# Score and mask matmuls in four 32-column stripes of the array, operand loads spread over a unit

## The edit

Each score matmul, in both passes, and each mask matmul becomes four instructions of 32 weight columns, each into its own 32 output partitions; their moving operand is the same. The operand loads of units 3 to 7 are issued one after every fourth Score of a unit rather than all at its end. Estimates of the scheduler change, among them the allowance ahead of a Weigh (200 to 10) and how far the maxima run ahead (0.85 to 0.5), so the order of TensorE's work changes too. Products, transposes and the work behind the attention stay.

```diff
@@ -72,7 +72,8 @@
 Project = namedtuple("Project", "tile side m n bank rested copied slot")
 Values = namedtuple("Values", "tile half n bank rested copied")
 FoldSpectral = namedtuple("FoldSpectral", "")
-Operands = namedtuple("Operands", "u scored")
+Operands = namedtuple("Operands", "u scored first count")
+LOADS = 1 + len(TERMS) * (1 + QT)
 PadRow = namedtuple("PadRow", "")
 ClearSums = namedtuple("ClearSums", "")
 Chunk = namedtuple("Chunk", "u qt r heads c width per_bank ring slot before")
@@ -155,7 +156,8 @@
                        h + per == GH)
 
 
-SECOND_PASS = GH * LENGTH * (LENGTH + P) // 2 // P
+STRIPE = 32
+UNIT_COLUMNS = GH * LENGTH * (LENGTH + P) // 2 // P
 
 
 class Attention:
@@ -176,6 +178,7 @@
         self.turned_ring, self.divided_ring, self.sums_at = {}, {}, 0
         self.banks, self.bank_at, self.ring_clear = list(SCORE_BANKS), {}, {}
         self.part, self.part_used = 0, [False] * PLACES
+        self.loads = []
 
 
 
@@ -190,8 +193,7 @@
         return self.ring_at()
 
     def lead(self):
-        total = len(UNITS) * SECOND_PASS * P
-        return SECOND_PASS * P * (1 - 0.85 * self.score_columns / total)
+        return UNIT_COLUMNS * (1 - 0.5 * self.score_columns / (len(UNITS) * UNIT_COLUMNS))
 
     def ring_at(self):
         return self.free.get(self.front.ring_slots[self.front.ring_at % len(self.front.ring_slots)], 0)
@@ -252,7 +254,7 @@
         t, weighed, at = self.sums
         self.sums = None
         self.steps.append(TakeSums(t, weighed, self.divided_ring.get(t - 2, -1) + 1))
-        self.act = max(self.act, at) + 560
+        self.act = max(self.act, at) + 480
         self.sums_at = self.act + self.LAG
         self.to_divide.append((t, self.sums_at))
 
@@ -272,9 +274,11 @@
         self.steps.append(Score(u, qt, kb, q0, heads, n, bank, self.bank_at.get(bank, -1) + 1,
                                 self.ring_clear.pop(bank, 0), kb == 0 and heads[0] == 0, self.part, at))
         self.bank_at[bank] = n
-        self.act = max(self.act, self.pe + self.PE_LAG) + width / 1.4 + 195
+        self.act = max(self.act, self.pe + self.PE_LAG) + width / 1.4 + 112
         self.exped_at[n] = self.act + self.LAG
         self.score_columns += width
+        if self.loads and n % 4 == 0:
+            self.steps.append(self.loads.pop(0))
         if not ends:
             return
         ready, selected = self.act + self.LAG, 0
@@ -287,7 +291,7 @@
         self.to_weigh.append((u, qt, kb, q0, at, self.part, self.n_score, selected, ready))
         if qt == QT - 1 and kb == BPB - 1:
             if u + 3 < len(UNITS):
-                self.steps.append(Operands(u + 3, self.n_score))
+                self.loads = [Operands(u + 3, self.n_score, n, 1) for n in range(LOADS)]
             if u == GROUPS + 1:
                 self.steps.append(Residuals(self.divided_ring[GROUPS * QT - 1] + 1))
 
@@ -302,7 +306,7 @@
         self.steps.append(Weigh(u, qt, u * QT + qt, [b[2:6] for b in blocks], blocks[-1][6], max(b[7] for b in blocks),
                                 first, last))
         self.n_weigh += 1
-        self.pe = max(self.pe, max(b[-1] for b in blocks), self.sums_at if first else 0) + 200
+        self.pe = max(self.pe, max(b[-1] for b in blocks), self.sums_at if first else 0) + 10
         for block in blocks:
             self.pe += 853 * (TILE - block[3]) / TILE
             if block[3] != 2 * P:
@@ -363,18 +367,18 @@
     steps = plan.steps
     for tile in range(TPB):
         take(plan.project_tile(tile), 6)
-    steps += [Operands(0, 0), FoldSpectral(), Operands(1, 0)]
+    steps += [Operands(0, 0, 0, LOADS), FoldSpectral(), Operands(1, 0, 0, LOADS)]
     attention = Attention(plan)
     owed = 0
     attention.chunk()
     for tile in range(TPB, TILES):
         for _ in plan.project_tile(tile):
             owed += PULL_A
-            while attention.max_columns < min(owed, SECOND_PASS * P):
+            while attention.max_columns < min(owed, UNIT_COLUMNS):
                 if attention.to_send and attention.to_send[0][-1] <= attention.pe:
                     attention.send()
                 attention.chunk()
-    steps += [PadRow(), Operands(2, 0), ClearSums()]
+    steps += [PadRow(), Operands(2, 0, 0, LOADS), ClearSums()]
     while attention.step():
         pass
     plan.divided_ring = attention.divided_ring
@@ -866,11 +870,16 @@
             for n, h in enumerate(step.heads):
                 bank = m.bank[MAX_BANKS[step.slot][n // step.per_bank]]
                 o = n % step.per_bank * w
-                mm = pe.matmul(bank[:, o:o + w], m.q_op[slot][:, step.qt, h, step.r * P:(step.r + 1) * P],
-                               m.k_op[slot][:, h, step.c * TILE:step.c * TILE + w], start=True, stop=True)
+
+                for q in range(0, P, STRIPE):
+                    mm = pe.matmul(bank[q:q + STRIPE, o:o + w],
+                                   m.q_op[slot][:, step.qt, h, step.r * P + q:step.r * P + q + STRIPE],
+                                   m.k_op[slot][:, h, step.c * TILE:step.c * TILE + w], start=True, stop=True,
+                                   skip_group_check=True)
                 if step.c == step.qt:
-                    mm = pe.matmul(bank[:, o + w - P:o + w], m.ident_b[:, :], m.masks[:, 1, :],
-                                   start=False, stop=True, skip_group_check=True)
+                    for q in range(0, P, STRIPE):
+                        mm = pe.matmul(bank[q:q + STRIPE, o + w - P:o + w], m.ident_b[:, q:q + STRIPE], m.masks[:, 1, :],
+                                       start=False, stop=True, skip_group_check=True)
             mm.then_inc(s.ring_filled, 1)
 
         elif isinstance(step, SendMaxima):
@@ -896,8 +905,11 @@
             if step.before:
                 pe.wait_ge(s.exped, step.before)
             for n, h in enumerate(step.heads):
-                mm = pe.matmul(m.bank[step.bank][:, n * w:(n + 1) * w], m.k_op[slot][:, h, step.kb * P:(step.kb + 1) * P],
-                               m.q_op[slot][:, step.qt, h, step.q0:TILE], start=True, stop=True)
+                for k in range(0, P, STRIPE):
+                    mm = pe.matmul(m.bank[step.bank][k:k + STRIPE, n * w:(n + 1) * w],
+                                   m.k_op[slot][:, h, step.kb * P + k:step.kb * P + k + STRIPE],
+                                   m.q_op[slot][:, step.qt, h, step.q0:TILE], start=True, stop=True,
+                                   skip_group_check=True)
             mm.then_inc(s.scored, 1)
 
         elif isinstance(step, Weigh):
@@ -929,8 +941,7 @@
 
 
 def operand_bytes(u):
-    loads = [GH + 1 + len(TERMS) * (1 + QT) if i < 3 else 1 + len(TERMS) * (1 + QT) for i in range(u % 3, u + 1, 3)]
-    return 16 * sum(loads)
+    return 16 * (LOADS * (u // 3 + 1) + GH)
 
 
 def tensor_back(nc, m, s, plan, front):
@@ -1847,35 +1858,35 @@
     m_half = g * GH * HD // P
 
     tiles_done = TPB * (b + 1)
-    for side in range(2):
-        sp.wait_ge(s.parts_out[side * KC + m_half], 16 * tiles_done)
-    if u < 3:
-        if u == 1:
-            sp.wait_ge(s.fold_copied, 5)
-        if u == 2:
-            for i in range(4):
-                sp.wait_ge(s.parts_out[i], 16 * TILES)
-            sp.wait_ge(s.v_copied, 2 * TILES)
-            sp.wait_ge(s.pad_row_out, 16)
-        for h in range(GH):
-            sp.dma_start(m.k_op[slot][0:EXTRA, h, :], m.t["c_key_rows"].bitcast(BF16)).then_inc(s.op_in[slot], 16)
-    else:
-        sp.wait_ge(s.scored, operands_free(u))
-    sp.dma_start(m.q_op[slot][0:EXTRA, :, :, :],
-                 m.t["c_query_rows"].bitcast(BF16)[:, g, :, :, :]).then_inc(s.op_in[slot], 16)
-    for i, (q_part, k_part) in enumerate(TERMS):
-        rows = slice(EXTRA + i * HD, EXTRA + (i + 1) * HD)
-        q_src, k_src = (m.split_dram[side, part, g * GH * HD:(g + 1) * GH * HD, b * LENGTH:(b + 1) * LENGTH]
-                        .rearrange("(h r) n -> r h n", h=GH) for side, part in ((0, q_part), (1, k_part)))
-        sp.dma_start(m.k_op[slot][rows, :, :], k_src).then_inc(s.op_in[slot], 16)
-        for qt in range(QT):
+    if step.first == 0:
+        for side in range(2):
+            sp.wait_ge(s.parts_out[side * KC + m_half], 16 * tiles_done)
+        if u < 3:
+            if u == 1:
+                sp.wait_ge(s.fold_copied, 5)
+            if u == 2:
+                for i in range(4):
+                    sp.wait_ge(s.parts_out[i], 16 * TILES)
+                sp.wait_ge(s.v_copied, 2 * TILES)
+                sp.wait_ge(s.pad_row_out, 16)
+            for h in range(GH):
+                sp.dma_start(m.k_op[slot][0:EXTRA, h, :], m.t["c_key_rows"].bitcast(BF16)).then_inc(s.op_in[slot], 16)
+        else:
+            sp.wait_ge(s.scored, step.scored)
+    for n in range(step.first, step.first + step.count):
+        if n == 0:
+            sp.dma_start(m.q_op[slot][0:EXTRA, :, :, :],
+                         m.t["c_query_rows"].bitcast(BF16)[:, g, :, :, :]).then_inc(s.op_in[slot], 16)
+            continue
```

(14 more changed lines are left out.)

## The computation

```python
q, k, v = (proj(q_w), proj(k_w), proj(v_w))          # (2, 16, 2048, 16)
scores = jnp.einsum('bhid,bhjd->bhij', q, k) / scale
scores = scores + alibi[None]
scores = jnp.where(causal[None, None], scores, -jnp.inf)
attn = jax.nn.softmax(scores, axis=-1)
out = jnp.einsum('bhij,bhjd->bhid', attn, v)
...
# then: @ o_w, layer norm, a spectral linear layer, layer norm,
# a channel attention, layer norm, an 8-expert feed-forward, layer norm
```

## Where the time went without the edit

| | before |
|---|---|
| timed, median | 1651.46 us |
| profiled execution, time / span | 1650.46 / 1648.4 us |
| TensorE busy | 1455.5 us (88%) |
| VectorE busy | 1069.8 us (65%) |
| ScalarE busy | 864.8 us (52%) |
| stretch 850 to 1000 us: TensorE / VectorE / ScalarE busy | 148.95 / 123.05 / 106.09 us of 150 |
| weighing (L915) matmul instructions, whole span | 2560 (8 a key block of 4 heads) |
| masks (L872) matmul instructions, whole span | 512 |
| mean granted TensorE clock | 0.946 |

### Profiler output for the unedited kernel

How to read it: one execution, slowest core, us unless ns; L and a number is a source line. 1 busy time by engine, 2 the same in 40 slices (tenths; PEclk the granted TensorE clock), 3 DMA queues, 4 the chain that set the end, 5 groups by cost and what they waited for, 6 DMA issues and landing times. The chain is left out here.

```text
span 1648.4 us, 25377 instructions
## 1 busy us (share of the span) xinstructions
PE 1455.5 (88%) x9140; PEld 810.3 (49%) x9140; DVE 1069.8 (65%) x1985; ACT 864.8 (52%) x1791; POOL 241.0 (15%) x380
## 2 busy tenths in 40 slices
PE   7657579989999899899899999889887739999998
PEld 4434223323333333233333333378665319999997
DVE  2136457867868688678688787065356836677676
ACT  3213256756757567567577676854334614333333
POOL 4112100101100101011001010100011440111111
PEclk9988889999999999999999999999898859999999
DMA  7794720430700703407110000064004144545542
GB/s 233 148 124 123 120 26 1 54 38 2 87 5 7 85 2 45 46 2 79 12 37 1 2 1 1 15 249 163 1 1 153 42 159 177 185 167 184 186 172 87
DMA packets 76311, 132.91 MB, mean 81 GB/s; under 512 B 11938, under 2 KB 62619, under 8 KB 70812
## 3 DMA queue, kind: packets, MB, share of 16 engines
q1 hardware_dynamic: 69612, 120.14, 32.0%
q0 software_dynamic: 3408, 8.43, 1.5%
q10 hardware_dynamic: 3168, 2.72, 0.5%
HBM read 67.77 MB, written 23.11 MB: 55 GB/s over the span
## 5 line engine op out<-in xcount | busy, mean ns | idle before, releaser
L1387 DVE TENSOR_REDUCE part_max<-pair 128x2 f32<-128x1024 f32 (+2 forms) x576 | 648.1, 1163 | 192.2 <-PE pair L869 98.3
L1220 ACT ACTIVATE big<-pair 128x512 f32<-128x512 f32 (+1 forms) x1120 | 571.6, 594 | 296.6 <-PE pair L899 293.4
L899 PE MATMUL pair<-big 128*128 128x512 bf16 (+3 forms) x1280 | 339.7, 350 | 55.1 <-DMA big<-max_t 53.5
L869 PE MATMUL pair<-big 128*128 128x512 bf16 (+3 forms) x1280 | 353.3, 353 | 36.7 <-DMA big<-split_dram 24.6
L915 PE MATMUL pair<-big 128*17 128x512 f32 (+3 forms) x2560 | 290.4, 542 | 3.5 <-POOL big L1758 2.0
L869 PEld LDWEIGHTS pair<-big 128*128 128x128 bf16 x1280 | 113.4, 98 | 268.0 <-DVE part_max L1387 89.5
L899 PEld LDWEIGHTS pair<-big 128*128 128x128 bf16 x1280 | 115.7, 98 | 215.6 <-ACT big L1220 82.5
L1233 ACT ACTIVATE std<-moments,eps_col 128x1 f32<-128x1 f32 (+1 forms) x110 | 32.5, 295 | 265.3 <-DVE moments L1430 261.9
L1134 PE MATMUL pair<-big,tok 128*128 128x128 f32 x1248 | 148.3, 278 | 2.7 <-DMA tok<-big 1.5
L1134 PEld LDWEIGHTS pair<-big,tok 128*128 128x128 f32 x1248 | 147.8, 195 | 5.2 <-DVE big L1658 3.3
L1146 PE MATMUL pair<-big 128*128 x624 | 141.0, 379 | 0.0
(11 more groups left out here) (162 smaller groups left out, 1350.6 us busy)
## 6 DMA issues: line engine op xcount, KB each, us to landing
tok<-big SPq DMA_DIRECT2D x39, 1024.0 KB
big<-in_L_ffn_w SPq DMA_DIRECT2D x16, 1024.0 KB, 12.1
split_dram<-big SPq DMA_DIRECT2D x32, 384.0 KB, 2.7
big<-split_dram SPq DMA_DIRECT2D x48, 256.0 KB, 13.7
big<-split_dram SPq DMA_DIRECT2D x192, 64.0 KB, 14.1
big<-routed_dram SPq DMA_DIRECT2D x39, 129.0 KB, 2.1
tok<-in_L_attn_x SPq DMA_DIRECT2D x8, 512.0 KB, 11.6
big<-in_c_query_rows SPq DMA_DIRECT2D x8, 512.0 KB, 5.8
```

Of the source, the lines that this page charges most:

```text
L869: mm = pe.matmul(bank[:, o:o + w], m.q_op[slot][:, step.qt, h, step.r * P:(step.r + 1) * P], m.k_op[slot][:, h, step.c * TILE:step.c * TIL ...
L899: mm = pe.matmul(m.bank[step.bank][:, n * w:(n + 1) * w], m.k_op[slot][:, h, step.kb * P:(step.kb + 1) * P], m.q_op[slot][:, step.qt, h, s ...
L1220: act.activation(m.p_ring[:, step.place, step.heads[0]:step.heads[-1] + 1, step.at:step.at + w], m.bank[step.bank][:, 0:len(step.heads) * ...
L1387: dve.tensor_reduce(m.part_max[(step.u * QT + step.qt) % 2][:, step.r, step.heads[0]:step.heads[0] + n, step.c], banks[:, :, 0:w], X, ALU. ...
```

## Forecast, written ahead of the run

TensorE was taken to bound the attention, until VectorE binds. 61 + 20 - 15 - 20 = 46 us off gave 1605 us, 8 times in 10 between 1565 and 1652.

## Measured

The edit saved 2.7% of the run time.

The kernel after takes 1608.46 us (median of 4, 1604.69 to 1609.88), the kernel before 1654.05 us in the runs beside it: ratio 0.9726, 95% interval 0.969 to 0.9762. It is faster by about 45 us; 1605 us was forecast.

The account below looks back on a forecast made before the run.

Parts of the forecast that it names:

- 61 us for pauses: Around each Weigh, 0.10 + 0.14 us where TensorE goes between one tile and four stripes; about 265 Weighs, 61 us removed.
- 20 for waits: Score waits 26.9 us for the maxima's DMA behind load bursts; spread loads should free about 20.
- 15 for transposes: The maxima's 32 transposes and 32 divisions, now alone in full width, add up to 64 x 0.23 = 15 us.
- 20 for narrow matmuls: 512 masks and 256 narrow scores in stripes may be bound by issue: 42 us added at 27 ns, else nothing; 20 taken.
- The strongest way to slower: Stripes take 40 ns to issue: 128-column matmuls and masks cost 82 us, 256-column 14; 1681 us; slower by over 0.5%: 0.14.

## Afterwards

### Why the prediction was right, and where it was not

The forecast was 1605 us from 1651; 1608.46 was measured, ratio 0.9726. The total was right in part by luck: several of its terms were wrong and offset each other. It was added up as 61 us for pauses and 20 for waits, less 15 for transposes and 20 for narrow matmuls; the runs have 36 for the loads, 22 for the stripes, and 15 lost by the new order. (265 Weighs at 0.24 us are 64 us, not 61; the trace has 267.)

The main cause of the gain is the spreading of the operand loads. By itself, in full width and in the old order, it took the kernel from 1651.2 to 1614.9 us, 36 us. Stripes on top of it took off another 22, to 1593.1 us. The new order of steps that came with the change gave 15 back, to 1608.5. Stripes without spread loads were worth nothing: 1648.9 us, ratio 0.9993 (0.9977 to 1.0008).

- *The loads were sized at 20 us; they are worth 36.* The forecast counted only the wait of 26.9 us in which Score stood until the maxima's rows arrived behind the burst. It assumed that 20 of these would come free; with the loads spread alone all of them did. And it left out what the stop does to TensorE's clock: before, the granted clock was 0.97 over 300 to 800 us, and in 8 us at the restart behind the first of these stops, for which TensorE had stood 5.6 us, it was 0.57, between its levels of 1.2 and 2.4 GHz; with the loads spread it was 1.00. The Trainium skill, "TensorE: Matmul & The Clock Gate", under What's actually happening, tells of these two levels, and the rows agree. TensorE was busy for 22 us at the lower level before, which by an estimate costs 11 us of work. The 27 and the 11 us make 38, of which some 5 us of new short waits of TensorE for VectorE (6.5 against 1.2) take back a part; 36 were measured.
- *The pauses around each Weigh were sized at 61 us, from 0.24 us a Weigh.* The mechanism was right: a boundary between full width and stripes stops the stream for 0.10 to 0.14 us, and where both sides are striped the gap is mostly 0.02 us or less. The opposite test shows it too: with only the second pass back in full width, 1036 more boundaries, the kernel took 1681.25 us, 73 more. The Trainium skill says on "TensorEngine Tiling (Array Packing)", under Tiling Modes, that a change of tiling mode drains the engine; the pause of 0.10 us at each change agrees with that. What failed is the step from the pauses to the time. Less the 15 us of the next point the forecast has 46 us of pauses, and the traces with the stripes put in alone or with spread loads have some 44 less (57 us into and out of Weighs before, 10 after, 3 new behind the divisions). By the plain count it is 398 boundaries fewer, 40 us at 0.10 us each. Only 22 us came out in the time. Of the missing 18 to 22 us, the trace of the kernel with stripes and spread loads in the old order shows 10 as five waits that look like waits for instructions (below), and up to 3 as time at the lower clock level behind two of them. The rest was not located; a TensorE without pauses meeting the pace of its partners would fit, since VectorE was busy for 83% of 300 to 800 us there.
- *15 us for transposes left in full width were too many.* The transposes of the maxima (48 weight columns) stood between pauses of about 0.10 us already before. Only the way from the 32 divisions to the next score is new, 0.10 us each, 3 us. Some 5 us more stay of what the 61 us count as gone, between Weighs and these transposes and divisions; together that is 8.
- *20 us for narrow matmuls bound by issue did not exist.* Four stripes of 128 columns gave way to the next matmul after 0.06 us, as one full-width matmul does.
- *The order of steps was not priced.* The diff changes four of the scheduler's estimates. Two of them make the new order, the time that ScalarE is thought to need for a Score and the allowance ahead of a Weigh; the bound on how far the maxima run ahead changes no step, in its old form or its new. With the old order the same kernel took 1593.1 us instead of 1608.5; in full width the old order is better by 12 us. After the change Score waits 8.5 us for the maxima's rows where 2.9 are left in the old order: these are eight waits, one in each unit and at the same place of it. In seven of the eight units the new order puts only some 2 us of scores and weighing there between the transpose of the maxima and the Score that needs them, the old one some 4 (an estimate from the program's steps and the streaming times above). TensorE's waits sum to 26.6 against 20.2 us between 240 and 1000 us. That accounts for 6 of the 15; the rest is open.

What the forecast missed altogether is that the stripes gain nothing while the loads come in bursts. They doubled the instruction traffic (74 packets of the instruction queue to 146), and around the bursts of loads that fill the DMA engines TensorE stood for up to 7.7 us at a time, 48 us in 12 waits for nothing that the profile shows, among them in the middle of a Weigh, where the program has no wait. These took the place of the 27 us for the maxima's rows and of about half of the pauses won; some 12 us more were lost in ways only partly located. Spreading the loads, with every step and instruction of TensorE unchanged, took this kernel from 1648.9 to 1593.1 us. And full-width matmuls cut into four along the moving operand, under the old bursts, stood for 34 us in 9 such waits at the five bursts; that kernel took 1683.07 us, more than half of its loss being the shorter matmuls themselves. So the waits come from the number of instructions together with the burst, not from the striping. That the instructions themselves come late is read from the traces and was not tested separately, but it is regular: at all 24 such stops of over 0.5 us in the three kernels, a 16 KB packet of the instruction queue ends 1.2 to 2.0 us ahead of the restart. The Trainium skill, "Runtime: NRT & Kernel Launch", under Instruction fetch mechanics, tells that an engine refills its instructions in 16 KiB blocks by DMA and that this is mostly hidden. Here it was hidden in the full-width kernel even under the bursts, which shows none of these waits, and not once the instructions were many and short.

The strongest way to slower that was named, stripes bound by issue at 40 ns, did not occur.

### What to carry to other kernels

Where matmuls in column stripes alternate with full-width ones, count the boundaries: here each stopped the stream for 0.10 to 0.14 us, and bringing the neighbours into the same form paid 18 to 22 us, while doing it for only one of two passes lost more than all of it. Under bursts of loads it paid nothing. A large burst of loads costs more than the wait behind it, through TensorE's clock and through its instructions when these are many and short; issue such loads spread over the time that they have. When a change carries new scheduler estimates, time the old order beside the new one.

### What was not expected

- Four stripes stream as fast as one full-width matmul, in all widths from 128 to 512 columns: a block of 512 columns took 0.216 us either way. Four short matmuls at full width do not: 0.223 us.
- A burst of 31 loads (some 14 us from issue to landing, against 6 to 8 when spread) went with stops of TensorE of up to 7.7 us, some in the middle of a step.
- The best of the measured kernels, at 1593.06 us, is not the changed one but the changed one in the old order.
